# Row sums of the path's way back moved from TensorE to VectorE, with a changed turn into it and a changed order behind it

**Profile.** The page is one execution under the profiler, slowest core; times in us unless marked ns, Lnnn a source line. Parts: engine busy times, 40 slices in busy tenths (PEclk is TensorE's granted clock), DMA queues, the critical chain, the costliest instruction groups (busy, mean ns, idle before and its releaser), DMA issues. The chain is left out here.

```text
span 805.3 us, 15446 instructions; the slowest of 8 cores (801.7 to 805.3 us)
## 1 busy us (share of the span) xinstructions
PE 611.3 (76%) x4239; PEld 376.9 (47%) x4239; DVE 716.1 (89%) x4083; ACT 360.5 (45%) x1191; POOL 94.6 (12%) x112
## 2 busy tenths in 40 slices
PE   3954666666666666668788879797679799999996
PEld 2423334443434443346556656575335354445453
DVE  5789999999999999989999998979689978977893
ACT  3654455555554556665444444464123232232331
POOL 3430000000000000000000000000144531322211
PEclk9985555555555555555555555555599899999998
DMA  8121112212112111400000100000200000000000
GB/s 250 50 85 35 24 23 37 24 22 37 23 23 25 34 24 23 96 30 14 28 24 25 28 24 15 11 2 2 66 13 14 14 27 14 14 14 13 14 14 27
DMA packets 55476, 25.89 MB, mean 32 GB/s; under 512 B 44644, under 2 KB 45156, under 8 KB 55392
## 3 DMA queue, kind: packets, MB, share of 16 engines
q1 hardware_dynamic: 55392, 24.90, 13.7%
HBM read 19.66 MB, written 5.23 MB: 31 GB/s over the span
## 5 line engine op out<-in xcount | busy, mean ns | idle before, releaser
L638 PE MATMUL edge<-f_R,shift_back 64*64 64x2 f32 x636 | 117.8, 253 | 113.7 <-DVE f_R L598 109.2
L638 PEld LDWEIGHTS edge<-f_R,shift_back 64*64 64x64 f32 x636 | 90.4, 201 | 173.8 <-DVE f_R L598 173.8
L864 DVE TENSOR_TENSOR_SCAN b_N<-codes,b_N 64x33 f16<-64x33 f16 x636 | 135.7, 213 | 9.6 <-ACT codes L947 4.8
L670 ACT ACTIVATE f_u<-edge,big_edge 64x2 f32<-64x2 f32 x318 | 82.0, 258 | 134.6 <-PE edge L638 133.8
L947 ACT ACTIVATE codes<-edge,last_edge 64x2 f16<-64x2 f32 x318 | 83.8, 264 | 111.9 <-PE edge L911 109.4
L1726 PE MATMUL m_gu<-wgu,m_xT 128*128 128x512 f16 (+1 forms) x576 | 122.0, 369 | 2.7 <-DVE m_h L1608 2.2
L898 PE MATMUL b_sums<-b_X,ident 64*64 64x8 f16 (+1 forms) x1343 | 115.6, 193 | 0.0
L598 DVE TENSOR_TENSOR_SCAN f_R<-f_u,f_Dr 64x17 f32<-64x17 f32 x636 | 110.6, 174 | 1.2
L592 DVE TENSOR_TENSOR f_u<-f_R 64x16 f32<-64x16 f32 x636 | 100.6, 158 | 1.6 <-PEq L166 0.9
L898 PEld LDWEIGHTS b_sums<-b_X,ident 64*64 64x64 f16 x1343 | 100.7, 151 | 0.0
L911 PE MATMUL edge<-b_N,shift_on 64*64 64x2 f16 x318 | 66.7, 210 | 40.0 <-DVE b_N L864 34.7
(11 more groups left out here) (188 smaller groups left out, 1029.1 us busy)
## 6 DMA issues: line engine op xcount, KB each, us to landing
p_raw<-in_L_ffn_w_gate_dram SPq DMA_DIRECT2D x11, 256.0 KB, 3.4
p_raw<-in_L_ffn_w_up_dram SPq DMA_DIRECT2D x11, 256.0 KB, 3.6
f_Dr<-table SPq DMA_DIRECT2D x160, 16.0 KB, 1.9
d_xin<-in_x_dram SPq DMA_DIRECT2D x4, 512.0 KB, 7.9
table<-d_s SPq DMA_DIRECT2D x8, 256.0 KB, 2.1
m_craw<-in_ctx_dram SPq DMA_DIRECT2D x2, 1024.0 KB, 6.9
m_xin<-in_x_dram SPq DMA_DIRECT2D x8, 256.0 KB, 2.6
p_raw<-in_L_ffn_w_down_dram SPq DMA_DIRECT2D x8, 256.0 KB, 2.7
```

What stands on the lines that cost most here:

```text
L638: nc.tensor.matmul(edge[:, (s // 2) % 2, 0:2], c["shift_back"][:, :], R[:, r - 1:r + 1, CW], start=True, stop=True).then_inc(shifted, 1)
L670: nc.scalar.activation(u[:, at:at + 2, 0], edge[:, (s // 2) % 2, 0:2], ACT.Identity, bias=c["big_edge"][0:PD, 0:1]).then_inc(placed, 1)
L864: nc.vector.tensor_tensor_scan(N[:, rho, 0:1 + 2 * CW], codes.halves(SLOTS - 1 - done), N[:, (rho + 1) % BODY, 0:1 + 2 * CW], 1.0, ALU.is_ ...
```

**Timings so far.**

| what | value |
|---|---|
| median of 3 runs | 807.95 us (807.6 to 808.73) |
| profiled execution | 806.98 us, span 805.3 us on the slowest core (801.7 to 805.3) |
| VectorE (DVE) busy | 716.1 us, 89% |
| TensorE (PE) busy | 611.3 us, 76% |
| ScalarE (ACT) busy | 360.5 us, 45% |
| GpSimd (POOL) busy | 94.6 us, 12% |
| scans of the way back | first at 347.7 us, last at 569.2 us |
| mean granted TensorE clock | 0.660 on the slowest core |

**Reference program.**

```python
R = cumulative cost: r[i,j] = D[i,j] + min(r[i-1,j], r[i,j-1], r[i-1,j-1])   # D: euclidean distances
path = backtrack from (511, 511), at each cell argmin(diagonal, up, left)
expanded = zeros.at[j_idx].add(ctx[i_idx] * valid)
x = x + expanded                                    # ctx aligned to layernorm(x)
z = layernorm(x)
h = silu(fp4_linear(z, w_gate)) * fp4_linear(z, w_up)
out = x + fp4_linear(h, w_down)                     # fp4_linear: quantise both operands in blocks of 16
```

**Change tried.** On the way back the sums of `X` over its 17 columns are a reduction on VectorE, at row 3 of each chunk, which takes a place from the fill; the matmuls that added the columns, the copies into `red` and one of two `X` buffers go. `FINE` is 18 instead of 20. In the last chunk of the way in there are no fill steps; the codes of the chunk before it are compared there. The edges of the first rows of the way back are written ahead by GpSimd, so its first row waits for the codes alone, and the kept turn counts are waited for at the first `X`. The early part copies low halves in 128-column pieces and makes the boxes of two tiles. In the feed-forward the box of tile 1 is made on VectorE, GpSimd's box of tile 2 comes behind the first `rstd`, the order of VectorE's first turn differs, and the last tile's product with the down weights is in two parts, the first ahead of the last transposes.

```diff
             fill.vector(dve, chunk, 2 * q)
+            if chunk == CHUNKS_ - 1 and q < 2:
+                compare(dve, chunk - 1, 2 * q)
             dve.wait_ge(min_done, s + 1)
             nc.vector.tensor_tensor_scan(R[:, r, 0:1 + CW], u[:, r % (2 * CH), :], Dr[:, r, :],
                                          BIG, ALU.min, ALU.add).then_inc(row_done, 1)
-            if q in CODE_ROWS and chunk:
+            if chunk == CHUNKS_ - 1:
+                if q < 2:
+                    compare(dve, chunk - 1, 2 * q + 1)
+                if q == 2:
+                    compare(dve, chunk - 1, 4)
+            elif q in CODE_ROWS and chunk:
                 compare(dve, chunk - 1, CODE_ROWS.index(q))
...
-        for step in range(5):
-            if CODE_ROWS[step] >= rows_of(CHUNKS_ - 1):
-                compare(dve, CHUNKS_ - 2, step)
...
-        path_room.clear(pool, gr)
+        path_room.clear(pool, gr, codes, c)
...
-                if pair == 3 and chunk:
+                if pair == 3 and 0 < chunk < CHUNKS_ - 1:
                     for group in late_groups(chunk - 1):
                         after(group)
-        for group in late_groups(CHUNKS_ - 1):
-            after(group)
+        for chunk in (CHUNKS_ - 2, CHUNKS_ - 1):
+            for group in late_groups(chunk):
+                after(group)
         keep_turns(CHUNKS_ - 2)
         keep_turns(CHUNKS_ - 1)
-        act.wait_ge(turns_kept, CHUNKS_)
-        act.sem_inc(codes_ready, 1)
...
-    LOW = 64
+    LOW = P
...
-    def box(self, k, i):
-
-
-        cols = self.c["columns"][:, 0:P]
+    def box(self, n, k, i):
+
+
+        cols, pa = self.c["columns"][:, n * P:(n + 1) * P], (self.pa, self.pa1)[n][:, i, :]
         if k == 0:
-            return self.nc.vector.tensor_scalar(self.pa[:, i, :], cols, self.first[:, i, 0:1], 1.0, ALU.is_ge, ALU.mult)
-        return self.nc.vector.scalar_tensor_tensor(self.path[:, i, :], cols, self.last[:, i, 0:1], self.pa[:, i, :],
+            return self.nc.vector.tensor_scalar(pa, cols, self.first[:, i, 0:1], 1.0, ALU.is_ge, ALU.mult)
+        return self.nc.vector.scalar_tensor_tensor(self.path[:, n, i, :], cols, self.last[:, i, 0:1], pa,
                                                    ALU.is_le, ALU.mult)
...
-        self.X = sb("X", [PD, 2, CH, 1 + CW])
+        self.X = sb("X", [PD, CH, 1 + CW])
...
+    def clear(self, pool, gr, codes, c):
         for t, v in ((self.N[:, :, :], 0.0), (self.red[:, :], 0.0),
                      (gr[:, 0, 0:1], 0.0), (gr[:, 0, 1:1 + CW], 1.0)):
             self.nc.gpsimd.memset(t, v).then_inc(self.cleared, 1)
-
-
-CLEARED = 4
+        self.nc.gpsimd.tensor_copy(codes.edges(ROWS - LAG, LAG),
+                                   c["last_edge"][0:PD, :].to_broadcast([PD, LAG])).then_inc(self.cleared, 1)
...
-        def counts(chunk):
+        def counts(chunk, step):
 
 
             lo = BODY - CH * (chunk % NCH + 1)
             slot = SLOTS - CH * (chunk + 1)
             rows = CH if chunk else CH - skipped
-            if chunk > 1:
-                dve.wait_ge(summed, chunk - 1)
-            nc.vector.scalar_tensor_tensor(X[:, chunk % 2, 0:rows, :], N[:, lo:lo + rows, 0:1 + 2 * CW:2], 0.0,
-                                           gr[:, slot:slot + rows, :], ALU.is_gt, ALU.mult).then_inc(x_done, 1)
-
-        dve.wait_ge(codes_ready, CB)
+            if step == 0:
+                if chunk == 0:
+                    dve.wait_ge(turns_kept, CHUNKS_)
+                nc.vector.scalar_tensor_tensor(X[:, 0:rows, :], N[:, lo:lo + rows, 0:1 + 2 * CW:2], 0.0,
+                                               gr[:, slot:slot + rows, :], ALU.is_gt, ALU.mult).then_inc(x_done, 1)
+            else:
+                if chunk == CHUNKS_ - 1:
+                    dve.wait_ge(x_done, CHUNKS_)
+                with nc.allow_low_precision(reason="whole numbers up to 2048"):
+                    nc.vector.tensor_reduce(red[:, slot:slot + rows], X[:, 0:rows, :], AX.X,
+                                            ALU.add).then_inc(sum_done, 1)
+
+        dve.sem_inc(row_done, skipped)
+        dve.sem_inc(placed, 1 + skipped // 2)
+        dve.wait_ge(codes_ready, CB - 1)
         for done in range(skipped, SLOTS):
             chunk, q = divmod(done, CH)
             rho = BODY - 1 - done % BODY
             if done % 2 == 0:
                 dve.wait_ge(placed, done // 2)
             if q in COUNT_ROWS and chunk:
-                counts(chunk - 1)
+                counts(chunk - 1, COUNT_ROWS.index(q))
...
-            if chunk >= EARLY_CHUNK and q not in COUNT_ROWS and (chunk > EARLY_CHUNK or q > 1):
-                early.vector(dve, (chunk - EARLY_CHUNK) * (CH - 1) + q - 1 - (q > 0), cnt, cnt_ready, cnt_out)
+            if chunk >= EARLY_CHUNK and q not in COUNT_ROWS:
+                early.vector(dve, (chunk - EARLY_CHUNK) * (CH - 2) + q - (q > 1) - (q > 3) - 3, cnt, cnt_ready, cnt_out)
...
-        counts(CHUNKS_ - 1)
-        dve.wait_ge(x_done, CHUNKS_)
-        with nc.allow_low_precision(reason="whole numbers up to 2048"):
-            nc.vector.tensor_reduce(red[:, 0:CH], X[:, (CHUNKS_ - 1) % 2, :, :], AX.X, ALU.add).then_inc(sum_done, 1)
+        for step in range(2):
+            counts(CHUNKS_ - 1, step)
...
-        def add_columns(chunk, part):
-
-
-            rows = CH if chunk else CH - skipped
-            if part == 0:
-                pe.wait_ge(x_done, chunk + 1)
-                if chunk > 1:
-                    pe.wait_ge(sum_done, chunk - 1)
-            for k in range(part * 5, min(part * 5 + 5, 1 + CW)):
-                last = nc.tensor.matmul(sums[:, chunk % 2, 0:rows], c["ident"][0:PD, 0:PD],
-                                        X[:, chunk % 2, 0:rows, k], start=(k == 0), stop=(k == CW))
-            if part == 3:
-                last.then_inc(summed, 1)
-
         pe.wait_ge(room.cleared, CLEARED)
         for chunk in range(CHUNKS_):
             for pair in range(CH // 2):
                 done = chunk * CH + 2 * pair + 1
                 rho = BODY - 1 - done % BODY
-                if done + LAG < SLOTS:
+                if skipped < done < SLOTS - LAG:
                     pe.wait_ge(row_done, done + 1)
                     pe.wait_ge(placed, done // 2)
                     nc.tensor.matmul(edge[:, (done // 2) % 2, 0:2], c["shift_on"][:, :],
                                      N[:, rho:rho + 2, 2 * CW], start=True, stop=True).then_inc(shifted, 1)
-                before = chunk - 1 - (pair == 0)
-                if before >= 0:
-                    add_columns(before, (pair - 1) % 4)
...
-            act.wait_ge(shifted, done // 2 + 1)
+            act.wait_ge(shifted, (done - skipped) // 2 + 1)
...
-        def keep_sums(chunk):
-            rows, slot = CH if chunk else CH - skipped, SLOTS - CH * (chunk + 1)
-            act.wait_ge(summed, chunk + 1)
-            nc.scalar.activation(red[:, slot:slot + rows], sums[:, chunk % 2, 0:rows], ACT.Copy).then_inc(sum_done, 1)
...
-ORDERS = {0: ["z"] + FIRST_X[:7] + ["M"] + FIRST_X[7:] + "g0 g1 m E Z X0 X1 X2 X3 X4 X5 g2 X6 X7 X8 X9".split(),
+ORDERS = {0: "z x0 x1 x2 x3 g0 x4 x5 M g1 x6 x7 x8 x9 m E Z X0 X1 X2 X3 X4 X5 g2 X6 X7 X8 X9".split(),
...
-COUNT_ROWS = (1,)
+COUNT_ROWS = (1, 3)
...
+    if chunk == CHUNKS_ - 1:
+        return []
...
-FINE = 20
+FINE = 18
...
-        box(1, 0, 1)
         rstd_of(0)
-        pool.wait_ge(x_steps, STEPS)
-        box(2, 0, 2)
 
         def turn(n, b, t):
             if inside(n, -2):
                 low(n - 2, qh, hhi, hlo)
             if inside(n, 1):
                 rstd_of(n + 1)
+            if n == 0:
+                box(2, 0, 2)
+                low(1, qx, xhi, xlo)
             if inside(n, 3):
                 box(n + 3, (n + 3) // NT, (n + 3) % NT)
-            if inside(n, 1):
+            if n and inside(n, 1):
                 low(n + 1, qx, xhi, xlo)
...
-        early.box(0, 0).then_inc(box0, 1)
+        early.box(0, 0, 0).then_inc(box0, 1)
         dve.wait_ge(box0, 1)
-        early.box(1, 0).then_inc(path_ready, 1)
+        early.box(0, 1, 0).then_inc(path_ready, 1)
+        early.box(1, 0, 0).then_inc(box0, 1)
+        dve.wait_ge(box0, 2)
+        early.box(1, 1, 0).then_inc(path_ready, 1)
         enter(0, 0)
-        mask(1)
         normalise(0, 0)
...
+        def down(n, chunks=CHUNKS):
+
+            if chunks[0] == CHUNKS[0]:
+                pe.wait_ge(y_ready, n)
+            for f, k in chunks:
+                pe.wait_ge(ht_ready, n * 3 + CHUNKS.index((f, k)) + 1)
...
             gate_up(n, t, 0, 0)
             gate_up(n, t, 0, 1)
-            if h_:
+            if h_ and n > 2:
                 turn_h(n - 2, 0)
             gate_up(n, t, 1, 0)
             gate_up(n, t, 1, 1)
+            if h_ and n == 2:
+                turn_h(n - 2, 0)
             if h_:
                 turn_h(n - 2, 1)
...
-        for n in (T - 2, T - 1):
-            for i in range(3):
-                turn_h(n, i)
-            down(n)
```

(90 more changed lines are left out.)

**After the run.** Change in run time: -0.66%.

The changed kernel takes 802.85 us (median of 10 runs, 801.87 to 803.86) against 808.33 us before (10 runs, 807.17 to 810.19): ratio 0.9934, 95% interval 0.9924 to 0.9944, faster by 5.5 us.

What follows compares the result with a forecast made beforehand. The prediction took VectorE to set the way back's pace, with idle time behind edges to win. Way back -6 us, turn -1.8 us and feed-forward about -1.3 us made -9 us: 799 us, range 791 to 807.

Steps and rivals of the forecast that it cites:

- Edges, not VectorE's work, as what the way back can win: Way back: removing column sums from between edge shifts saves half of VectorE's 11.5 us idle, plus 2 us in last rows: -8 us.
- A reduction costs a row no more than the fill step it displaces: Way back: each of 79 reductions (0.28 us) replaces a fill step (0.27 us), so its row should cost the same.
- The prediction's strongest rival: Way back: VectorE sets every row, 79 reductions add 14 us, other parts give back 4 and 3: 815 us; slower given 0.08.
- VectorE sets the pace: Way back: VectorE was taken as the pacing engine, busy 106.11 of 113 us and 55.40 of 60 us.
- +2 us for displaced and wider steps: Way back: fill steps move to bare rows at its end, coarse weight units need fewer rows; +2 us allowed for wider instructions.
- The net of the way back: Way back: -8 us from the column sums and last rows with +2 us for wider instructions, -6 us.
- The turn, -1.8 us: Turn: VectorE's 2.37 us wait for first edges and kept counts becomes a wait for one group of codes, -1.8 us.
- the sum: Whole kernel: way back -6 us, turn -1.8 us, feed-forward about -1.3 us, split last product nothing; -9 us.
- -1.3 us for z of tile 1, the normalised second tile: Feed-forward: z waited 2.06 us for rstd behind GpSimd's box; the new order gives back about 1.3 us.
- Nothing for the split last product: Feed-forward's end: no gain taken, since the product's first part still waits for the buffer that VectorE frees.

**Why the prediction was right about the way back and wrong about the feed-forward.**

The time went from 808.33 to 802.85 us, ratio 0.9934 (0.9924 to 0.9944); 799 us was predicted with a range of 791 to 807 us. The main cause of the gain is that the matmuls that added the columns no longer stand in TensorE's queue between one edge shift and the next: put back at their old places, on constants and with nobody waiting for them, they lengthened the way back from 214.9 to 224.9 us, and VectorE's wait for placed edges rose from 0.5 to 6.0 us. All 10 us came ahead of even rows, the only ones that wait for an edge.

- **Edges, not VectorE's work, as what the way back can win: right, and larger than thought.** In 173 us of the way back VectorE was idle for 11.5 us; the prediction took half of that for the column sums, and 2 us in the last rows, -8 us in all. The stretches from a scan to the next even row, which waits for a placed edge, fell by 10.3 us, on the slowest cores by 7.8 us in the 490 rows of those 173 us and by 2.6 us behind them; the matmuls alone are worth 10.0 us, and the idle time in those 173 us fell to 2.8 us. An edge shift began over 0.1 us after its row in 99 of 316 cases before and in 11 after. The Trainium skill, TensorE: Matmul & The Clock Gate, section "The mechanism", says that matmuls start and end strictly in the order of the program; this case's traces agree, since TensorE was already waiting for the row at only 129 of 318 shifts with the column sums in its queue, and at 218 of 316 without them.
- **A reduction costs a row no more than the fill step it displaces: right within 0.03 us.** A row with one is 0.32 us long, as one with a 128x128 fill step is. The stretches that hold the 79 reductions grew by 2.0 us in all, since some of those rows had held a smaller step or none. The prediction's strongest rival, 14 us for the 79, needed VectorE to be the limit of every row, and it was not.
- **"VectorE sets the pace": right for part of the rows only.** With all 79 reductions left out, the rows that had held them were 0.07 us shorter each, 5.7 us in all, but the whole way back only 1.5 us: at the even rows 4.2 us came back, most of it at the row just behind, whose step starts when ScalarE has placed the edge. In the changed kernel too, then, the edges hold many of the even rows: with the reductions that step starts within 0.06 us of the end of the placing in 60 of 78 chunks, without them in 71.
- **+2 us for displaced and wider steps: too small.** The stretches to odd rows, which wait for no edge, grew by 3.8 us: 2.0 us where the reductions stand and 1.8 us elsewhere; which of the latter is displaced steps, coarse weight pieces or early copies was not tried. With matmuls back in the column sums' places the way back was 3.5 us longer than before the change, which is close to it. The net of the way back, -6.5 us against -6 us predicted, came out of two terms that were both too small, so its closeness is in part luck.
- **The turn, -1.8 us: right.** The stretch from the last scan of the way in to the first of the way back went from 4.0 to 2.2 us; VectorE's wait there fell from 2.37 to 1.11 us, and what it waits for are codes now and no edge.
- **The end of the way back: not in the sum.** From the last scan to the first z the stretch fell by 2.0 us. VectorE waited 2.83 us for the last counts before and 1.23 us after. With the column matmuls back, 1.3 of the 2.0 us returned: those of the last chunks stood in the queue ahead of the last count too.
- **-1.3 us for z of tile 1, the normalised second tile: right, but the step stopped there, and that is where the forecast failed.** z of tile 0 to z of tile 1 went from 14.3 to 13.0 us. The same edit put GpSimd's low half of tile 1 ahead of its box of tile 3. The low half waits for VectorE's quantisation and ScalarE's copy, to 594.74 us, GpSimd idled 6.70 us for it, and the box behind it kept VectorE waiting 5.27 us. z of tile 1 to z of tile 2 went from 12.5 to 17.2 us. With only these two exchanged it was 14.0 us, so at least 3.2 us of the 4.7 us are that order.
- **Nothing for the split last product: wrong by 1.1 us.** The first part did not start early, as predicted, though by the profile it waited for ScalarE's copy of the earlier transposes and not for the buffer, which VectorE had read for the last time 1.0 us before. Not weighed was that the last transposes and their copy, which cost no gap before, now lie bare between the parts (0.50 and 0.81 us). With the product whole the stretch from the last z to the last y fell from 64.8 to 63.7 us.

Added up by the stretches: 9.9 us are won up to the first z and 1.3 us to the second, more than the 9 us of the sum; then 4.7, 1.2 and 1.1 us are given back, which the sum did not have. The 1.2 us between the z of tile 2 and that of tile 7 are not a loss on every core: before the change three cores took 132.3 to 132.4 us and five 130.4 to 130.9 us there, after it all took 132.0 to 132.2 us; what sets this was not tried. The medians of the stretches add up to -4.2 us, the cores' median spans of the profiled executions, 804.2 and 799.5 us, give -4.7 us, and the runs' medians -5.5 us.

**What to carry to other kernels.**

Where a short loop runs through several engines, read a queue by its wait at the loop's step and not by the engine's busy share: work that nobody waits for costs time when it stands ahead of a step that somebody does. Moving such work onto the engine that looks busiest can pay if that engine really waits for this step: here VectorE was busy for 89% of the span, and the rows that wait for no edge became 3.8 us longer in all, those that wait for one 10.3 us shorter. And what the busiest engine is then relieved of need not be won, as it may only wait longer at the same step. When an instruction is moved up in an in-order queue, ask what it waits for itself, and who waits for what now stands behind it.

**What the runs showed that was not expected.**

Dependent scans on VectorE leave room between them that another instruction uses for much less than its own length. Without the reduction the scan of row 3 of a chunk started 0.25 us after that of row 2, with a reduction of 0.26 us between them 0.32 us. The 79 reductions, 20 us if they were laid end to end, took 5.7 us in their own rows. That the way back as a whole was only 1.5 us longer with them has another reason, the next even row's wait for its edge, so the smaller figure is no price of an instruction.
